# A two-layer equivariant graph network on one core: the pass by source loaded as whole runs, its weights loaded under another block, its row padded to 328 words

## The chip, the cores and the metric

One core of one Trainium2 chip runs the whole program in a single launch. The metric is the device time of one execution in microseconds; the median of three runs of the kernel before is 7179.62 us (7175.7 to 7182.31).

## What is computed

The program takes 12,500 nodes of 160 features (64 scalars and 32 vectors of three) and 200,000 edges with a source and a destination node each. Two layers of message passing follow each other. The part of the reference that the change touches is the second one, which sums over the source:

```
rhat = edge_attr / norm(edge_attr);  sh1 = sqrt(3) * rhat
w = relu(edge_feature @ W_fc1) @ W_fc2;  w0..w4 = split(w)
xs, xv = s[dst], v[dst]
out0a = w0 * xs
out0b = w3 * (einsum('emi,ei->em', xv, sh1) / sqrt(3))
out1a = (w1 * xs)[:, :, None] * sh1[:, None, :]
out1b = w2[:, :, None] * xv
out1c = w4[:, :, None] * (cross(xv, sh1[:, None, :]) / sqrt(2))
agg = segment_sum(concat(out0a, out0b, out1a, out1b, out1c), src) / 32
```

Linear maps with small weight matrices, a gate and a residual sum close the layer.

## The kernel before, in words

`program` (L2238) runs stages one after another. Each stage is a block in which the five engines have their own instruction lists and meet through semaphores; at its end all engines join in a barrier and the stage's semaphores are cleared (L89 to L92), and only then does the next stage begin.

The order is: `constants` (masks and ramps on POOL), `prepare_weights` (L1078: VectorE clears eight weight tiles, SP then issues 52 loads of small weight blocks, and when all have landed, VectorE scales some of them and TensorE multiplies a few pairs), `examine_destinations` (L197: SP loads the destination keys twice, shifted by one; a chain on VectorE with four steps of TensorE finds the first edge of each block of 128 nodes), `count_edges` and `rank` (each loads the source keys; their result is the place of each edge in the order of the sources), `edge_records` (L650), tables of groups, the first layer (`before_gnn0`, `edges_gnn0`, `between`), then `to_source_order`, `edges_gnn1` and `after_gnn1`.

`to_source_order` (L1764) goes through the edges in the order of the destinations, 512 at a time (440 steps), and makes for each edge one row of 325 words: a mixed part (`B_Y`, 32 words), `w4*v` (`B_W4V`, 96), the source (`B_SRC`, 1), the direction with its first component again (`B_SH`, 4 words: x, y, z, x), `w2*v` (`B_W2V`, 96), `w0*s` (`B_W0`, 64) and the dot product (`B_DOT`, 32). POOL scatters the finished rows to their places by source with four indirect DMAs of 128 rows a step (L2104).

`edges_gnn1` (L2112) is the pass by source: 488 groups of 512 rows, which lie one behind another in memory. For each group SP loads the rows into one of four buffers (L2153; partition p takes rows 4p to 4p+3). In a buffer each row has 517 words: the 325 loaded ones and behind them 96 for the cross product (`CROSS`) and 96 for the spread mixed part (`YSH`), so that a partition's four rows arrive as four runs of 1,300 bytes, 517 words apart. ScalarE makes `YSH` with twelve scaled copies of 32 columns (L2173). VectorE subtracts the block's first node from the sources (L2200), makes the halves of the cross product with four multiplications (L2202 to L2205), compares the local source with a ramp to get a matrix of zeros and ones (L2211), subtracts the halves (L2214), and adds the sums of the group before the last to a running total (L2190). TensorE adds up the rows by node with four products of 128x128 by 128x384 (L2232; each takes two passes, so eight instructions a group), whose moving operand is the stretch from `B_W2V` to the end of `YSH`, 384 words in one run. SP may load a buffer again when TensorE has finished with the group that lay in it (the wait on `summed` at L2150); VectorE may make the next matrix of zeros and ones in one of two tiles when TensorE has finished with the group two before (L2210). After each load SP issues the store of an older total (L2145), which moves data only where a block of nodes ends.

```
sp.wait_ge(summed, i - (U - 1))
sp.dma_start(row[u][:, :, 0:ROW_B], group_rows(rows_b, found[0], G1)).then_inc(in_[u], 16)
```

Of the kernel before, what the change touches and what calls it, by code (L numbers as in the profile page):

```python
# [7 lines left out]
ALU = mybir.AluOpType  # L8
# [3 lines left out]
P = 128  # L12
# [3 lines left out]
TILES = 4  # L16
# [16 lines left out]
B_Y, B_W4V, B_SRC, B_SH, B_W2V, B_W0, B_DOT, ROW_B = 0, 32, 128, 129, 133, 229, 293, 325  # L33
# [120 lines left out]
def constants(nc, C):  # L154

    ctx = ExitStack()
    with ctx:
        a = Names(nc, ctx, "const")
        done, filled, halved = a.sem("done"), a.sem("filled"), a.sem("halved")
        block = ctx.enter_context(nc.Block())  # L160

# [35 lines left out]
def examine_destinations(nc, C, dst_and_end, cols, nb, n_edges, count, unsorted):  # L197
# [9 lines left out]
    with ctx:  # L207
# [870 lines left out]
def prepare_weights(nc, C, Wd, Wn):  # L1078
# [3 lines left out]
    with ctx:  # L1082
        a = Names(nc, ctx, "weights")
        l2 = {k: a.sb(f"l2{k}", [96, 96]) for k in ("sa", "sc", "va", "vc")}
        l3s, l3v = a.sb("l3s", [96, MS]), a.sb("l3v", [96, MV])
        l2T = a.sb("l2T", [96, 4 * 96])
        tps, mps = a.ps("t"), a.ps("m")
        zeroed, loaded, scaled, tr, ev, mm = (a.sem(s) for s in ("zeroed", "loaded", "scaled", "tr", "ev", "mm"))
        block = ctx.enter_context(nc.Block())
        loads = []  # L1090
        for i, m in enumerate(("Ws_l1_a", "Ws_l1_c", "Ws_sc_a", "Ws_sc_c")):
            loads.append((Wn["s0"][0:MS, i * MS:(i + 1) * MS], Wd["L0_gnn_" + m][:, :]))
        for i, m in enumerate(("Wv_l1_a", "Wv_l1_c", "Wv_sc_a", "Wv_sc_c")):
            for c in range(3):
                loads.append((Wn["v0"][c * MV:(c + 1) * MV, i * 96 + c * MV:i * 96 + (c + 1) * MV], Wd["L0_gnn_" + m][:, :]))

        loads.append((Wn["fc1_0"][0:ATTR0, :], Wd["L0_gnn_W_fc1"][:, :]))
        for j in range(2):
            loads.append((Wn["fc1_1"][j * 64:(j + 1) * 64, j * 64:(j + 1) * 64], Wd["L1_gnn_W_fc1"][:, :]))
            for to, of, n in ((0, 0, 160), (160, 192, MV), (192, 160, MV)):  # L1100
                loads.append((Wn["fc2_1"][j * 64:(j + 1) * 64, j * WN1 + to:j * WN1 + to + n], Wd["L1_gnn_W_fc2"][:, of:of + n]))

        for to, of, n in ((0, 0, MS), (MS, 2 * MS, MV), (MS + MV, MS, MS), (2 * MS + MV, 2 * MS + MV, MV)):
            loads.append((Wn["fc2_0"][0:H0, to:to + n], Wd["L0_gnn_W_fc2"][:, of:of + n]))
        for k, m in (("sa", "Ws_l2_a"), ("sc", "Ws_l2_c"), ("va", "Wv_l2_a"), ("vc", "Wv_l2_c")):
            loads.append((l2[k][:, :], Wd["L0_gnn_" + m][:, :]))
        loads.append((l3s[:, :], Wd["L0_gnn_Ws_l3"][:, :]))
        loads.append((l3v[:, :], Wd["L0_gnn_Wv_l3"][:, :]))
        loads.append((Wn["s1"][0:MS, 0:96], Wd["L1_gnn_W_skip0"][:, :]))
        loads.append((Wn["s1"][0:MS, 96:96 + MS], Wd["L1_gnn_W_nl0"][:, :]))  # L1110
        for i, m in enumerate(("W_skip1", "W_nl1")):
            for c in range(3):
                loads.append((Wn["v1"][c * MV:(c + 1) * MV, i * 96 + c * MV:i * 96 + (c + 1) * MV], Wd["L1_gnn_" + m][:, :]))
        loads.append((Wn["outs"][0:96, :], Wd["L1_gnn_W_out_s"][:, :]))
        for c in range(3):
            for k, of in (("outv_2", MS), ("outv_4", MS + MV)):
                loads.append((Wn[k][c * MV:(c + 1) * MV, c * MV:(c + 1) * MV], Wd["L1_gnn_W_out_v"][of:of + MV, :]))
        for j in range(2):
            loads.append((Wn["outv_1"][j * 64:(j + 1) * 64, j * MV:(j + 1) * MV], Wd["L1_gnn_W_out_v"][0:MS, :]))
# [26 lines left out]
        @block.tensor  # L1146
        def _(pe):
            pe.wait_ge(loaded, 16 * len(loads))
            for i, k in enumerate(("sa", "sc", "va", "vc")):
                last = nc.tensor.transpose(tps[0:96, i * 96:(i + 1) * 96], l2[k][:, :], C["ident"][0:96, 0:96])  # L1150
            last.then_inc(tr, 1)
            pe.wait_ge(ev, 1)
            at = 0
            for i, w, n in ((0, l3s, MS), (1, l3s, MS), (2, l3v, MV), (3, l3v, MV)):
                last = nc.tensor.matmul(mps[0:96, at:at + n], l2T[:, i * 96:(i + 1) * 96], w[:, :], start=True, stop=True)
                at += n
            last.then_inc(mm, 1)
# [1173 lines left out]
```

## Time and profile before

| | |
|---|---|
| runs | 7179.62 us median (7175.7 to 7182.31) |
| the profiled execution | 7209.19 us, span 7207.6 us |
| granted TensorE clock, mean | 0.971 |
| TensorE busy | 6638.1 us (92%) |
| VectorE busy | 5884.2 us (82%) |
| ScalarE busy | 4706.9 us (65%) |
| POOL busy | 3687.2 us (51%) |

How to read it: the span runs from the first to the last instruction of one execution that the hardware profiler recorded. Engines are PE (TensorE; PEld is its weight load), DVE (VectorE), ACT (ScalarE), POOL (GpSimd) and SP; "SPq" is SP's instruction queue, where DMAs are issued. A matmul's end is modelled and overlaps the next one's start, as do the recorded spans of VectorE and ScalarE, so that the distance from one start to the next says more than a duration. L2232 is line 2232 of the kernel; in brackets stands what ended the idle time before an instruction.

### The profile page before, as it was taken

The page shows a single profiled execution, that of the slowest core. Times are in us where ns is not written, and L with a number is a line of the kernel's source. Part 1 is how long each engine was busy: PE and PEld are TensorE (multiplying, and loading weights), DVE is VectorE, ACT ScalarE, POOL GpSimd, SP SyncE. Part 2 cuts the span into 40 slices and gives each one's busy share as a digit, 9 for nine tenths or more (in the row PEclk, how much of TensorE's full clock was granted, in tenths as well). Part 3 has the DMA queues.
Part 4 walks back from the last instruction along what each step waited for, and adds up shares of the span by engine and source line. Part 5 has one row for each costly group of instructions (what it writes and reads, how often), then busy time and mean ns, then how long its engine had stood idle before and what let it go on. Part 6 is the DMA issues. An engine that isn't in the chain of part 4 may idle for free. (4 is left out here: it accounts for less than half of the span.)

```text
span 7207.6 us, 170928 instructions
## 1 busy us (share of the span) xinstructions
PE 6638.1 (92%) x30921; PEld 4564.2 (63%) x30921; DVE 5884.2 (82%) x15737; ACT 4706.9 (65%) x17656; POOL 3687.2 (51%) x4040
## 2 busy tenths in 40 slices
PE   3929899999999999898999999999999799999998
PEld 1306555555555555577888888888888455554557
DVE  5767688888888888655777777777777799999996
ACT  1934577777777777554555555555555699999994
POOL 0004677777777777633777777777777200000002
PEclk8969899999999999899999999999999899999999
DMA  0034333333333333865666666666665588888888
GB/s 22 0 113 112 76 74 77 79 79 81 83 84 85 87 87 88 62 164 168 195 191 188 190 184 186 183 186 179 182 178 142 149 252 252 251 252 247 250 247 272
DMA packets 1104908, 1077.63 MB, mean 150 GB/s; under 512 B 403728, under 2 KB 1012532, under 8 KB 1104140
## 3 DMA queue, kind: packets, MB, share of 16 engines
q1 hardware_dynamic: 910748, 622.46, 32.9%
q0 software_dynamic: 194096, 454.49, 21.4%
q14 instruction: 46, 0.38, 0.0%
q8 instruction: 18, 0.29, 0.0%
HBM read 716.62 MB, written 622.92 MB: 186 GB/s over the span
## 5 line engine op out<-in xcount | busy, mean ns | idle before, releaser
L1601 POOL DMA_INDIRECT edge_gath<-x,edge_src x1760 | 1701.1, 967 | 614.6 <-issue 543.7
L2104 POOL DMA_INDIRECT rows_by_source<-route_row,route_at x1760 | 1712.3, 973 | 573.7 <-issue 527.7
L2232 PE MATMUL edge_a<-edge_row,edge_hot 128*128 128x384 f32 x3904 | 1334.8, 495 | 85.5 <-ACT edge_row L2173 77.8
L2173 ACT ACTIVATE edge_row<-edge_row 128x32 f32<-128x32 f32 x5856 | 1271.6, 307 | 145.2 <-DMA edge_row<-rows_by_source 141.9
L1739 PE MATMUL edge_a<-edge_msg,edge_hot 128*128 128x384 f32 x3520 | 1269.4, 504 | 0.7 <-DVE edge_acc L1676 0.7
L2232 PEld LDWEIGHTS edge_a<-edge_row,edge_hot 128*128 128x128 f32 x3904 | 701.8, 189 | 717.9 <-issue 266.6
L1739 PEld LDWEIGHTS edge_a<-edge_msg,edge_hot 128*128 128x128 f32 x3520 | 639.7, 192 | 705.5 <-issue 354.4
L1632 ACT ACTIVATE edge_msg<-edge_ws,edge_ids 128x64 f32<-128x64 f32 x3520 | 882.7, 335 | 1.1 <-DVE edge_ws L1711 1.1
L1500 POOL DMA_DIRECT2D out<-node_out x98 | 53.0, 541 | 1489.8 <-DVE node_out L1438 1454.4
L2056 PE MATMUL route_w<-all_fc,route_hid 128*128 128x224 f32 x3520 | 744.0, 354 | 0.3
L1755 PEld LDWEIGHTS edge_w<-all_fc,edge_hid 100*128 100x128 f32 x3520 | 604.4, 192 | 157.1 <-ACT edge_hid L1640 42.0
L1755 PE MATMUL edge_w<-all_fc,edge_hid 100*128 100x192 f32 x3520 | 654.4, 329 | 33.6 <-ACT edge_hid L1640 33.6
L2056 PEld LDWEIGHTS route_w<-all_fc,route_hid 128*128 128x128 f32 x3520 | 631.9, 190 | 11.7 <-issue 11.7
L1640 ACT ACTIVATE edge_hid<-edge_h 100x512 f32<-100x512 f32 x440 | 262.4, 596 | 540.4 <-PE edge_h L1749 540.4
L1621 ACT ACTIVATE edge_scaled<-edge_gath,edge_ids 128x160 f32<-128x160 f32 x1760 | 608.3, 418 | 0.1
L2033 PE MATMUL route_n<-route_node,route_hotT 128*128 128x160 f32 x3520 | 585.5, 309 | 0.0
L1676 DVE SCALAR_TENSOR_TENSOR edge_acc<-edge_acc,all_table,edge_a 128x384 f32<-128x384 f32 x880 | 536.0, 609 | 19.5 <-PE edge_a L1739 12.9
L1920 ACT ACTIVATE route_hid<-route_f 128x256 f32<-128x256 f32 x440 | 168.8, 384 | 573.1 <-PE route_f L2020 554.8
L1927 ACT COPY route_near<-route_n 128x640 f32<-128x640 f32 x440 | 304.5, 692 | 353.3 <-PE route_n L2033 342.9
L1891 DVE TENSOR_TENSOR route_w1x<-route_w,route_near 128x256 f32<-128x256 f32 x440 | 186.9, 425 | 397.9 <-PE route_w L2056 397.9
L1749 PE MATMUL edge_h<-edge_eT,all_fc 10*100 10x512 f32 x880 | 490.6, 637 | 21.1 <-DMA edge_eT<-in_ea10T 21.1
L2033 PEld LDWEIGHTS route_n<-route_node,route_hotT 128*128 128x128 f32 x3520 | 490.6, 190 | 28.9 <-issue 0.2
(276 smaller groups left out, 12190.3 us busy)
## 6 DMA issues: line engine op xcount, KB each, us to landing
edge_row<-rows_by_source SPq DMA_DIRECT2D x488, 650.0 KB
agg<-edge_acc SPq DMA_DIRECT2D x1368, 192.0 KB
route_node<-mixed SPq DMA_DIRECT2D x880, 80.0 KB
route_feat<-in_feat SPq DMA_DIRECT2D x880, 64.0 KB
node_agg<-agg SPq DMA_DIRECT2D x196, 192.0 KB
edge_gath<-x,edge_src POOLq DMA_INDIRECT x1760
rows_by_source<-route_row,route_at POOLq DMA_INDIRECT x1760
kept<-node_x POOLq DMA_DIRECT2D x98, 176.0 KB
```

The lines of the kernel that those rows point to most:

```text
L1601: pool.indirect_dma_start(out=gath[u % SLOTS][:, j, :], out_offset=None, in_=x1, in_offset=bass.IndirectOffsetOnAxis(ap=src[u][:, j:j + 1] ...
L1621: last_ = nc.scalar.activation(gsc[u % 2][:, j, :], gath[u % SLOTS][:, j, :], ACT.Copy, scale=ids[u][:, j, R_EA:R_EA + 1])
L1632: last_ = nc.scalar.activation(msg[u % 2][:, j, 96 * (c + 1):96 * (c + 1) + MS], ws[u % 2][:, j, :], ACT.Copy, scale=ids[u][:, j, R_EA + 1 ...
L1676: nc.vector.scalar_tensor_tensor(acc[at][:, h, :], prev, table[:, 2, bass.ds(i * 2 + h, 1)], aps[h][:, 0:AGG0], ALU.mult, ALU.add).then_in ...
L1739: last_ = nc.tensor.matmul(aps[h][:, 0:AGG0], hot[v][:, 2 * h + j, :], msg[v][:, 2 * h + j, :], start=j == 0, stop=j == 1)
L1749: nc.tensor.matmul(hps[0:H0, :], Wn["fc1_0"][0:ATTR0, :], eT[u][:, :], start=True, stop=True).then_inc(fc1, 1)
L1755: last_ = nc.tensor.matmul(wps[v][:, j * W_STRIDE:j * W_STRIDE + WN0], hid[0:H0, j * P:(j + 1) * P], Wn["fc2_0"][0:H0, :], start=True, sto ...
L2033: last_ = nc.tensor.matmul(nps[:, j * W_STRIDE:j * W_STRIDE + D], hotT[v][:, j * P:(j + 1) * P], node[u][:, j // 2, :], start=True, stop=True)
L2056: last_ = nc.tensor.matmul(wps[:, j * W_STRIDE:j * W_STRIDE + WN1], hid[v][:, (j // 2) * P:(j // 2 + 1) * P], Wn["fc2_1"][:, (j % 2) * WN1 ...
L2104: pool.indirect_dma_start(out=rows_b, out_offset=bass.IndirectOffsetOnAxis(ap=at[u][:, j:j + 1], axis=0), in_=row[u][:, j, :], in_offset=N ...
L2173: last_ = nc.scalar.activation(triple(u, YSH)[:, j, c, :], row[u][:, j, B_Y:B_Y + MV], ACT.Copy, scale=direction(u, c, c + 1)[:, j, :])
L2232: last_ = nc.tensor.matmul(aps[u][:, 0:AGG1], hot[v][:, j, :], row[u][:, j, B_W2V:WIDE], start=j == 0, stop=j == TILES - 1)
```

## The change

Three things are done at once.

In the pass by source a buffer becomes one flat run of words: first the four rows of a partition as they lie in memory (4 x 328 words), then four pieces of 192 words for what is made on chip (`CROSS` and `YSH`). The load writes one run of 5,248 bytes per partition. TensorE's moving operand becomes two runs of 192 words, one in the row and one in the made piece. VectorE's four multiplications become two, for which the direction gets a fifth word (x, y, z, x, y); the subtraction becomes two instructions; the subtraction of the block's first node goes into the comparison, which becomes a `scalar_tensor_tensor`. The three components of the cross product come out in another order, which the weights `outv_4` follow.

The row by source grows from 325 to 328 words: the fifth word of the direction and two words of padding, which VectorE clears once in each of the eight row buffers of `to_source_order`.

The 52 weight loads are issued by SP in `examine_destinations`, behind its two loads of keys; the eight clears go to `constants`, on VectorE; the rest of `prepare_weights` stands after `rank`. The tiles of six small weights become tiles of the whole program.

```
-B_Y, B_W4V, B_SRC, B_SH, B_W2V, B_W0, B_DOT, ROW_B = 0, 32, 128, 129, 133, 229, 293, 325
+B_Y, B_W4V, B_SRC, B_SH, B_W2V, B_W0, B_DOT, B_END, ROW_B = 0, 32, 128, 129, 134, 230, 294, 326, 328
@@ constants
+        @block.vector
+        def _(dve):
+            for k in ("s1", "v0", "v1", "fc1_1", "fc2_1", "outv_1", "outv_2", "outv_4"):
+                nc.vector.memset(Wn[k][:, :], 0.0).then_inc(cleared, 1)
+            dve.wait_ge(cleared, 8)
@@ examine_destinations
             sp.dma_start(keys[:, :], dst_and_end[0:e_pad].rearrange("(p c) -> p c", p=P)).then_inc(loaded, 16)
             sp.dma_start(after[:, :], dst_and_end[1:e_pad + 1].rearrange("(p c) -> p c", p=P)).then_inc(loaded, 16)
+            for to, of in loads:
+                sp.dma_start(to, of).then_inc(weights_in, 16)
@@ prepare_weights
-        @block.sync
-        def _(sp):
-            sp.wait_ge(zeroed, 8)
-            for to, of in loads:
-                sp.dma_start(to, of).then_inc(loaded, 16)
+        idle(C, block.scalar, block.gpsimd, block.sync)
         @block.vector
         def _(dve):
-            for k in ("s1", "v0", "v1", "fc1_1", "fc2_1", "outv_1", "outv_2", "outv_4"):
-                nc.vector.memset(Wn[k][:, :], 0.0).then_inc(zeroed, 1)
-            dve.wait_ge(loaded, 16 * len(loads))
+            dve.wait_ge(loaded, 16 * n_loads)
...
@@ to_source_order
+            for x in row:
+                nc.vector.memset(x[:, :, B_END:ROW_B], 0.0).then_inc(filled, 1)
...
-                nc.scalar.copy(row[u][:, :, B_SRC:B_SRC + 5], ids[u][:, :, R_SRC:R_SRC + 5]).then_inc(tail_ready, 1)
+                nc.scalar.copy(row[u][:, :, B_SRC:B_SRC + 6], ids[u][:, :, R_SRC:R_SRC + 6]).then_inc(tail_ready, 1)
...
+            pool.wait_ge(filled, U)
@@ edges_gnn1
-    CROSS, YSH, WIDE = ROW_B, ROW_B + 96, ROW_B + 192
+    CROSS, YSH, MADE = 0, 96, 192
+    ROWS = TILES * ROW_B
-        row = [a.sb(f"row{i}", [P, TILES, WIDE]) for i in range(U)]
+        room = [a.sb(f"row{i}", [P, 2 * (ROWS + TILES * MADE)]) for i in range(U)]
+        row = [x[:, 0:ROWS].rearrange("p (j w) -> p j w", j=TILES) for x in room]
+        own = [x[:, ROWS:ROWS + TILES * MADE].rearrange("p (j w) -> p j w", j=TILES) for x in room]
...
+        def message(u, j):
+
+            first, second = j * ROW_B + B_W2V, ROWS + j * MADE
+            return room[u][:, first:2 * second - first].rearrange("p (t w) -> p t w", t=2)[:, :, 0:MADE]
...
-                sp.dma_start(row[u][:, :, 0:ROW_B], group_rows(rows_b, found[0], G1)).then_inc(in_[u], 16)
+                sp.dma_start(row[u], group_rows(rows_b, found[0], G1)).then_inc(in_[u], 16)
...
-                nc.vector.tensor_tensor(local[v][:, :], row[u][:, :, B_SRC], table[:, 1, bass.ds(i, 1)].to_broadcast([P, TILES]),
-                                        ALU.subtract).then_inc(local_ready, 1)
-                nc.vector.tensor_tensor(left[v][:, :, 0:2, :], wv[:, :, 1:3, :], bcast(direction(u, 2, 4), 3, MV), ALU.mult)
-                nc.vector.tensor_tensor(right[v][:, :, 1:3, :], wv[:, :, 0:2, :], bcast(direction(u, 2, 4), 3, MV), ALU.mult)
-                nc.vector.tensor_tensor(left[v][:, :, 2, :], wv[:, :, 0, :], bcast(direction(u, 1, 2)[:, :, 0], 2, MV), ALU.mult)
-                nc.vector.tensor_tensor(right[v][:, :, 0, :], wv[:, :, 2, :], bcast(direction(u, 1, 2)[:, :, 0], 2, MV), ALU.mult)\
-                    .then_inc(halves_ready, 1)
-                dve.wait_ge(local_ready, i + 1)
+                nc.vector.tensor_tensor(left[v][:, :, :, :], wv, bcast(direction(u, 1, 4), 3, MV), ALU.mult)
+                nc.vector.tensor_tensor(right[v][:, :, :, :], wv, bcast(direction(u, 2, 5), 3, MV), ALU.mult).then_inc(halves_ready, 1)
...
-                nc.vector.tensor_tensor(hot[v][:, :, :], bcast(C["node_ramp"][:, :], 1, TILES), bcast(local[v][:, :], 2, P),
-                                        ALU.is_equal).then_inc(hot_ready, 1)
+                nc.vector.scalar_tensor_tensor(hot[v][:, :, :], bcast(C["node_ramp"][:, :], 1, TILES), table[:, 1, bass.ds(i, 1)],
+                                               bcast(row[u][:, :, B_SRC], 2, P), ALU.add, ALU.is_equal).then_inc(hot_ready, 1)
                 dve.wait_ge(halves_ready, i + 1)
-                nc.vector.tensor_tensor(triple(u, CROSS), left[v][:, :, :, :], right[v][:, :, :, :], ALU.subtract).then_inc(crossed, 1)
+                out = triple(own[u], CROSS)
+                nc.vector.tensor_tensor(out[:, :, 0:2, :], left[v][:, :, 0:2, :], right[v][:, :, 1:3, :], ALU.subtract)
+                nc.vector.tensor_tensor(out[:, :, 2, :], left[v][:, :, 2, :], right[v][:, :, 0, :], ALU.subtract).then_inc(crossed, 1)
...
-                    last_ = nc.tensor.matmul(aps[u][:, 0:AGG1], hot[v][:, j, :], row[u][:, j, B_W2V:WIDE],
+                    last_ = nc.tensor.matmul(aps[u][:, 0:AGG1].rearrange("p (t w) -> p t w", t=2), hot[v][:, j, :], message(u, j),
                                              start=j == 0, stop=j == TILES - 1)
@@ program
-        constants(nc, C)
-        prepare_weights(nc, C, Wd, Wn)
-        examine_destinations(nc, C, A["dst_and_end"], cols, nb, n_edges, counts[1], unsorted)
+        weights_in = a.sem("weights_in")
+        loads = weight_loads(Wd, Wn)
+        constants(nc, C, Wn)
+        examine_destinations(nc, C, A["dst_and_end"], cols, nb, n_edges, counts[1], unsorted, loads, weights_in)
         count_edges(nc, C, "count_src", A["src"], cols, nb, total, counts[0])
         rank(nc, C, "rank_src", A["src"], cols, nb, pos_b, total, counts[0])
+        prepare_weights(nc, C, Wn, weights_in, len(loads))
```

`weight_loads` lists the same 52 loads that `prepare_weights` listed.

## Rows read from the trace of the kernel before

**Rows 1.** Groups by line, all engines; busy, mean, idle before and its releasers

```profile
L2104 POOL DMA_INDIRECT rows_by_source<-route_row,route_at x1760 | 1712.3, 973 | 573.7 <-issue 527.7 <-ACT route_row L1958 19.2 <-ACT route_row L1965 16.2
L1601 POOL DMA_INDIRECT edge_gath<-x,edge_src x1760 | 1701.1, 967 | 614.6 <-issue 543.7 <-ACT edge_src L1613 70.9
L2232 PE MATMUL edge_a<-edge_row,edge_hot 128*128 128x384 f32 x3904 | 1334.8, 495 | 85.5 <-ACT edge_row L2173 77.8 <-DVE edge_acc L2190 2.1 <-issue 1.3
...
L2200 DVE TENSOR_TENSOR edge_local<-edge_row,all_table 128x4 f32<-128x4 f32 x488 | 75.9, 156 | 32.7 <-DMA edge_row<-rows_by_source 26.8 <-issue 3.3
```

**Rows 2.** Windows: the pass by source, and two loads of keys with little else moving

```profile
core 0: us, PE busy (x) PEld busy (x) DVE busy (x) ACT busy (x) POOL busy (x), PEclk, DMA share, GB/s
5668.00:7050.00 1382.00, 1334.28 (x3904) 701.81 (x3904) 1349.69 (x3903) 1271.57 (x5856) 0.00 (x0) 1.00 0.83 249
43.40:48.90 5.50, 0.00 (x0) 0.00 (x0) 0.07 (x1) 0.00 (x0) 0.00 (x0) 1.00 0.79 292
```

**Rows 3.** Line 2200, VectorE's first instruction of each group: ns, first and last start

```profile
L2200 DVE TENSOR_TENSOR edge_local<-edge_row,all_table x488: 146/154/165, 5668.4 to 7045.1; 128x4 f32<-128x4 f32 x163
```

**Rows 4.** Timeline, pass by source: start, duration; one group on VectorE and a load

```profile
6215.63 0.41 DVE L2202 TENSOR_TENSOR edge_left<-edge_row 128x256 f32<-128x256 f32 x1
6215.91 0.57 SPq L2153 DMA_DIRECT2D edge_row<-rows_by_source  x1
6215.97 0.41 DVE L2203 TENSOR_TENSOR edge_right<-edge_row 128x256 f32<-128x256 f32 x1
6216.30 0.28 DVE L2204 TENSOR_TENSOR edge_left<-edge_row 128x128 f32<-128x128 f32 x1
6216.51 0.28 DVE L2205 TENSOR_TENSOR edge_right<-edge_row 128x128 f32<-128x128 f32 x1
6216.71 0.68 DVE L2211 TENSOR_TENSOR edge_hot<-all_node_ramp,edge_local 128x512 f32<-128x512 f32 x1
...
6217.31 0.55 DVE L2214 TENSOR_TENSOR edge_row<-edge_left,edge_right 128x384 f32<-128x384 f32 x1
6217.78 0.60 DVE L2190 SCALAR_TENSOR_TENSOR edge_acc<-edge_acc,all_table,edge_a 128x384 f32<-128x384 f32 x1
...
6218.30 0.15 DVE L2200 TENSOR_TENSOR edge_local<-edge_row,all_table 128x4 f32<-128x4 f32 x1
...
6221.05 0.15 DVE L2200 TENSOR_TENSOR edge_local<-edge_row,all_table 128x4 f32<-128x4 f32 x1
```

**Rows 5.** Timeline, pass by source: TensorE inside one group

```profile
6378.36 2.84 PE L2232 MATMUL edge_a<-edge_row,edge_hot 128*128 128x384 f32 x8
```

**Rows 6.** Timeline, start of the pass by source: SP's first loads, ScalarE's first four groups

```profile
5664.04 18.45 SPq L2153 DMA_DIRECT2D edge_row<-rows_by_source  x7
5668.33 10.29 ACT L2173 ACTIVATE edge_row<-edge_row 128x32 f32<-128x32 f32 x48 [37.77 <-DMA edge_row<-rows_by_source]
```

**Rows 7.** Timeline, start of the program: first and last weight load, examination, next block

```profile
8.01 0.22 DVE L1130 MEMSET all_s<- 128x192 f32 x1 [8.01 <-PEq L92]
...
9.77 0.61 SPq L1125 DMA_DIRECT2D all_s<-in_L_gnn_Ws_l_a  x1
...
32.47 3.90 SPq L1125 DMA_DIRECT2D all_outv<-in_L_gnn_W_out_v  x8
37.91 0.22 DVE L1137 TENSOR_SCALAR all_s<-all_s 64x128 f32<-64x128 f32 x1 [28.17 <-DMA all_outv<-in_L_gnn_W_out_v]
...
42.61 0.36 SPq L232 DMA_DIRECT2D examine_keys<-in_dst_and_end  x1
...
64.83 0.26 DVE L300 TENSOR_TENSOR all_count<-examine_lower_row 128x98 f32<-128x98 f32 x1
66.02 0.33 SPq L338 DMA_DIRECT2D count_src_keys<-in_src  x1
```

**Rows 8.** Line 461: a moving operand whose columns lie 392 bytes apart

```profile
L461 PE MATMUL rank_src_ranks<-rank_src_base,all_ident x8: 1064/1066/1227, 147.8 to 154.1; 128*128 128x490 f32 x8
```

**Rows 9.** Window inside these eight instructions: columns as in rows 2

```profile
149.00:150.00 1.00, 1.00 (x2) 0.42 (x2) 0.00 (x0) 0.00 (x0) 0.00 (x0) 0.50 0.00 0
```

More of the change, by code:

```diff
@@ L151, in settle, with constants @@
     eng.sem_inc(C["settled"], 1)
-def constants(nc, C):
+def constants(nc, C, Wn):
     ctx = ExitStack()
@@ L194, in _, with examine_destinations @@
             pool.wait_ge(done, 8)
-def examine_destinations(nc, C, dst_and_end, cols, nb, n_edges, count, unsorted):
+def examine_destinations(nc, C, dst_and_end, cols, nb, n_edges, count, unsorted, loads, weights_in):
     e_pad, nb1, width = P * cols, nb + 1, 512
@@ L1075, in _, with weight_loads, prepare_weights @@
                 pool.wait_ge(stx[u], 32 * times(u, nb))
-def prepare_weights(nc, C, Wd, Wn):
+def weight_loads(Wd, Wn):
+    loads = []
+    for i, m in enumerate(("Ws_l1_a", "Ws_l1_c", "Ws_sc_a", "Ws_sc_c")):
+        loads.append((Wn["s0"][0:MS, i * MS:(i + 1) * MS], Wd["L0_gnn_" + m][:, :]))
+    for i, m in enumerate(("Wv_l1_a", "Wv_l1_c", "Wv_sc_a", "Wv_sc_c")):
+        for c in range(3):
+            loads.append((Wn["v0"][c * MV:(c + 1) * MV, i * 96 + c * MV:i * 96 + (c + 1) * MV], Wd["L0_gnn_" + m][:, :]))
+    loads.append((Wn["fc1_0"][0:ATTR0, :], Wd["L0_gnn_W_fc1"][:, :]))
+    for j in range(2):
+        loads.append((Wn["fc1_1"][j * 64:(j + 1) * 64, j * 64:(j + 1) * 64], Wd["L1_gnn_W_fc1"][:, :]))
+        for to, of, n in ((0, 0, 160), (160, 192, MV), (192, 160, MV)):
+            loads.append((Wn["fc2_1"][j * 64:(j + 1) * 64, j * WN1 + to:j * WN1 + to + n], Wd["L1_gnn_W_fc2"][:, of:of + n]))
+    for to, of, n in ((0, 0, MS), (MS, 2 * MS, MV), (MS + MV, MS, MS), (2 * MS + MV, 2 * MS + MV, MV)):
+        loads.append((Wn["fc2_0"][0:H0, to:to + n], Wd["L0_gnn_W_fc2"][:, of:of + n]))
+    for k, m in (("sa", "Ws_l2_a"), ("sc", "Ws_l2_c"), ("va", "Wv_l2_a"), ("vc", "Wv_l2_c")):
+        loads.append((Wn["l2" + k][0:96, :], Wd["L0_gnn_" + m][:, :]))
+    loads.append((Wn["l3s"][0:96, :], Wd["L0_gnn_Ws_l3"][:, :]))
+    loads.append((Wn["l3v"][0:96, :], Wd["L0_gnn_Wv_l3"][:, :]))
+    loads.append((Wn["s1"][0:MS, 0:96], Wd["L1_gnn_W_skip0"][:, :]))
+    loads.append((Wn["s1"][0:MS, 96:96 + MS], Wd["L1_gnn_W_nl0"][:, :]))
+    for i, m in enumerate(("W_skip1", "W_nl1")):
+        for c in range(3):
+            loads.append((Wn["v1"][c * MV:(c + 1) * MV, i * 96 + c * MV:i * 96 + (c + 1) * MV], Wd["L1_gnn_" + m][:, :]))
+    loads.append((Wn["outs"][0:96, :], Wd["L1_gnn_W_out_s"][:, :]))
+    for c in range(3):
+        for k, at, of in (("outv_2", c, MS), ("outv_4", (c + 1) % 3, MS + MV)):
+            loads.append((Wn[k][at * MV:(at + 1) * MV, c * MV:(c + 1) * MV], Wd["L1_gnn_W_out_v"][of:of + MV, :]))
+    for j in range(2):
+        loads.append((Wn["outv_1"][j * 64:(j + 1) * 64, j * MV:(j + 1) * MV], Wd["L1_gnn_W_out_v"][0:MS, :]))
+    return loads
+def prepare_weights(nc, C, Wn, loaded, n_loads):
     ctx = ExitStack()
@@ L1083, in prepare_weights @@
         a = Names(nc, ctx, "weights")
-        l2 = {k: a.sb(f"l2{k}", [96, 96]) for k in ("sa", "sc", "va", "vc")}
-        l3s, l3v = a.sb("l3s", [96, MS]), a.sb("l3v", [96, MV])
         l2T = a.sb("l2T", [96, 4 * 96])
         tps, mps = a.ps("t"), a.ps("m")
-        zeroed, loaded, scaled, tr, ev, mm = (a.sem(s) for s in ("zeroed", "loaded", "scaled", "tr", "ev", "mm"))
+        scaled, tr, ev, mm = (a.sem(s) for s in ("scaled", "tr", "ev", "mm"))
         block = ctx.enter_context(nc.Block())
-        loads = []
@@ L1091, in prepare_weights @@
[L1091 to L1117, printed above, removed]
@@ L1147, in _ @@
         def _(pe):
-            pe.wait_ge(loaded, 16 * len(loads))
+            pe.wait_ge(loaded, 16 * n_loads)
             for i, k in enumerate(("sa", "sc", "va", "vc")):
-                last = nc.tensor.transpose(tps[0:96, i * 96:(i + 1) * 96], l2[k][:, :], C["ident"][0:96, 0:96])
+                last = nc.tensor.transpose(tps[0:96, i * 96:(i + 1) * 96], Wn["l2" + k][0:96, :], C["ident"][0:96, 0:96])
             last.then_inc(tr, 1)
@@ L1153, in _ @@
             at = 0
-            for i, w, n in ((0, l3s, MS), (1, l3s, MS), (2, l3v, MV), (3, l3v, MV)):
-                last = nc.tensor.matmul(mps[0:96, at:at + n], l2T[:, i * 96:(i + 1) * 96], w[:, :], start=True, stop=True)
+            for i, w, n in ((0, "l3s", MS), (1, "l3s", MS), (2, "l3v", MV), (3, "l3v", MV)):
+                last = nc.tensor.matmul(mps[0:96, at:at + n], l2T[:, i * 96:(i + 1) * 96], Wn[w][0:96, :], start=True, stop=True)
                 at += n
@@ L2172, in step @@
                     for c in range(3):
-                        last_ = nc.scalar.activation(triple(u, YSH)[:, j, c, :], row[u][:, j, B_Y:B_Y + MV], ACT.Copy,
+                        last_ = nc.scalar.activation(triple(own[u], YSH)[:, j, c, :], row[u][:, j, B_Y:B_Y + MV], ACT.Copy,
                                                      scale=direction(u, c, c + 1)[:, j, :])
@@ L2194, in step @@
                 v = u % 2
-                wv = triple(u, B_W4V)
+                wv = triple(row[u], B_W4V)
                 dve.wait_ge(in_[u], k * 16 + 16)
```

18 lines of the change are left out of this document (8 added, 10 removed).

## The prediction

> **What bounds the kernel now.** I read the groups by line first, to see which stages the change can reach. In `to_source_order` POOL's scatters follow one another without a real pause: 1,760 of them at 973 ns busy with 573.7 us between them, nearly all "issue" [rows 1], make (1712.3 + 573.7) / 1760 = 1.30 us each, 2,286 us together. POOL hardly ever waits for another engine there (46 us at most), so its own pace sets that stage. Next I took the window of the pass by source [rows 2]: 1,382 us in which TensorE is busy for 1334, VectorE for 1350 and ScalarE for 1272, at the full granted clock, with the DMA engines at 0.83. Three engines look full, so busy time does not tell which one sets the pace; distances between starts do. VectorE begins its 488 groups from 5668.4 to 7045.1 us [rows 3]: (7045.1 - 5668.4) / 487 = 2.827 us a group. Inside one group its instructions start 0.34, 0.33, 0.21, 0.20, 0.60, 0.47 and 0.52 us apart, 2.67 from 6215.63 to 6218.30, and the small subtraction adds 0.07 to 0.08; from there to the next such start it is 2.75 [rows 4]. No gap stands in brackets there. So VectorE needs **2.74** and gets 2.827; the missing 0.083 are waits, of which (26.8 / 488) 0.055 are for the rows to land [rows 1]. TensorE's eight instructions of a group take 2.84 with the modelled end of the last (485 to 495 ns, [rows 1]), so (2.84 - 0.49) / 7 = 0.336 from start to start and 8 x 0.336 = **2.68** a group [rows 5]. ScalarE does four groups in 10.29 us [rows 6], **2.57** each. VectorE is the bound, by 0.06 over TensorE and 0.17 over ScalarE.
>
> A fourth limit is the ring of four buffers. SP issues a load at 6215.91; VectorE then stands at that group less two and starts on it at 6221.05, 5.14 later [rows 4]. A buffer's round is 4 x 2.827 = 11.31 us, so from VectorE's start to the next issue into the same buffer it is 11.31 - 5.14 = 6.17. The first load of the stage, issued at 5664.04, was there for ScalarE at 5668.33 [rows 6]: a landing takes 4.29 with nothing ahead of it. Slack is therefore under 5.14 - 4.29 = 0.85 a round.
>
> **Weights.** The stage's block runs from 8.01 to the start of the next at 42.61 [rows 7]: 34.60 us, and nearly all of it is SP issuing 52 loads from 9.77 to 32.47 + 3.90 = 36.37, 26.60 us, with the last landing at 37.91. After the change the examination starts at 8.01. SP issues its two key loads (0.42 each from the start of one to the next) and then the 52, to 8.01 + 0.85 + 26.60 = 35.46. VectorE's chain takes from 42.61 to 64.83 + 0.26, 22.48 us, and ends at 30.49; now SP ends last, not VectorE. From the chain's end to the next block's first issue it was 66.02 - 65.09 = 0.93, so that block starts at 36.39 instead of 66.02: **-29.63**. What is left of `prepare_weights` then stands by itself behind `rank`: from 37.91 to 42.61, **+4.70**, barrier included; nothing lies beside it. Net **-24.9**. Ends: were the 52 issues held until the keys have landed, 5.3 us more; were they no longer than VectorE's chain, 5.0 less: -20 to -30. The clears (0.22 us for one of 192 columns, eight of them to 9.75, [rows 7]) go beside POOL's constants, under which VectorE now sits idle for 8.01 us: nothing; 1.8 us without that cover.
>
> **Row of 328 words.** A scatter of rows costs POOL the same whatever the row: 967 ns for rows of 640 bytes, 973 for 1,300 [rows 1]; 12 bytes more are some 0.1 ns, 0.2 us in all. ScalarE copies 24 words for 20, VectorE writes the same words at other steps, both under POOL's pace. The eight clears of the padding (0.22 each at most, as above) lie beside the first loads' landing (4.29, [rows 6]), and POOL's added wait for them ends before its first scatter can have a finished row: nothing; 1.8 us if that cover were gone.
>
> **Pass by source, VectorE.** Out go the small subtraction (0.07), the four multiplications (0.34 + 0.33 + 0.21 + 0.20) and the single subtraction (0.47). In come two multiplications of 384 columns, priced like the subtraction of 384, 0.47 each, and a subtraction in two parts, 256 and 128 columns, 0.34 + 0.20. The comparison of 512 columns takes on the subtraction: it stays at 0.60 if that is free; scaled from the running total, the same kind of instruction, it would be 0.52 x 512 / 384 = 0.69. The total's step is 0.05 above a plain one of 384 columns (0.52 to 0.47), so I take **0.66** [rows 4]. Sum: 0.47 + 0.47 + 0.66 + 0.34 + 0.20 + 0.52 = **2.66** (2.60 to 2.69) instead of 2.74. One wait goes with the small subtraction; it cost no gap. The comparison still waits for TensorE two groups back, and behind it stand only VectorE's subtraction and total.
>
> **TensorE and ScalarE.** ScalarE's twelve copies write elsewhere, 2.57 as before. The moving operand comes in two runs of 192 words; no row shows that form. The nearest has its columns 392 bytes apart: eight instructions of 490 columns start (154.1 - 147.8) / 7 = 0.90 apart [rows 8] at a granted clock of 0.50 [rows 9], 1.2 GHz, where 0.336 x 490 / 384 x 2 = 0.86 would be expected from [rows 5]: at most 5% more for a break at every column. For one break I take nothing, so 2.68; the ends are 2.68 and 2.82.
>
> **Loads.** 249 GB/s at a share of 0.83 are 300 GB/s per full share; the key loads, with 1,570 words a partition in one run, move 292 at 0.79, 370 [rows 2]. So runs of 5,248 bytes should take the share from 0.83 to about 0.83 x 300 / 370 = 0.67 and leave the landing at 4.29 or a little under. SP's issue should fall from 0.57 [rows 4] to the 0.36 of a load with one run per partition [rows 7]; SP waits either way.
>
> The Trainium skill (DMA: Bandwidth & Descriptors, Specifications) has it that transfers run at line rate from 512 bytes on; by that, 1,300-byte runs would already be as good as 5,248-byte ones. The rows differ by 370 to 300, though with other traffic beside the second; the price of the rule is worked out as the second rival.
>
> **Sum.** VectorE 2.66 and TensorE 2.68 are now level. Of the 0.083 of waits I keep 0.03 above the longer one, since the rows arrive with less DMA time in the way but two level engines wait for each other through two tiles: 2.71 a group. (2.827 - 2.71) x 488 = **-57**. With the weights -57 - 25 = **-82**. The profiled execution took 7209.2 us and would take 7127. The median of the runs is 29.6 lower, at 7179.6, and the difference is carried over: **7098**.
>
> **Rivals.** First, *better than level* (chance 0.20): the comparison stays at 0.60 and TensorE, always with a group in hand, loses less at a group's start. For it: VectorE's floor would be 2.60 and ScalarE's is 2.57. Against it: the total's step is above a plain one. At 2.64, 0.187 x 488 = 91, with the weights 116: 7064.
>
> Second, *the landing takes over* (0.20): one long run per partition lands no sooner, the buffers' ring binds. With 6.17 for the rest of the round and a landing between 4.29 and 5.14, say 4.7, it gives (4.7 + 6.17) / 4 = 2.72, and with the waits of now (0.07 to 0.08) 2.79: 18 us, with the weights 43: 7137. For it: even a bare landing gives (4.29 + 6.17) / 4 = 2.62, close to the other limits, and DMA is the main releaser of VectorE now [rows 1]. Against it: [rows 2]. The skill's rule above would lead here.
>
> Third, *slower* (0.04): the break in the moving operand costs TensorE time at each instruction. The weights' 25 us are 0.05 a group; it turns slower when TensorE's period passes 2.88, at 0.02 us a break. At 0.04 it is 8 x 0.376 + 0.03 = 3.04 a group, +104 - 25: 7259. Against it: [rows 8] show some 5% for breaks at every column.
>
> Fourth, *the pass doesn't move* (0.06): a wait that I don't see keeps 2.83 a group. Then the weights alone count, 0 to 25 us: 7155 to 7180.
>
> **Numbers.** The forecast has 0.50 and its own range of 7078 to 7118 (period 2.68 to 2.75, weights 20 to 30). The range of 7060 to 7150 takes in that, the landing, and most of the first rival; left out are the third and fourth and two fifths of the first, 0.18. A measurement of this kernel can tell 0.2%, 14 us, from no change: faster are the forecast, the first two rivals and half of the fourth, 0.93; within it the other half, 0.03; slower 0.04.
>
> **What would show it.** Right: the next block's first SP issue near 36.4 us, with SP's last weight load before it and not VectorE's chain; some 4.7 us of weights behind `rank`; VectorE's distance between groups near 2.71, its comparison near 0.74 long; the DMA share near 0.67; TensorE's steps still at 0.336. The step on the level engines is wrong if that distance is below 2.66 or above 2.75; the one on the loads if the share stays above 0.75; the one on the break if TensorE's steps grow. The whole is wrong if the scatters' pace moves off 1.30 us.

## The result, and the profile after

The changed kernel takes **7143.51 us** (median of 5 runs, 7140.25 to 7148.91), the kernel before, beside it, 7182.31: a ratio of 0.9947, with a 95% interval of 0.9933 to 0.9962. That is 38.8 us less, where 82 were forecast; it lies inside the range, near the number of the second rival (7137). The profiled executions, 7209.2 before and 7140.9 after, lie 68.3 apart: the profile of before was 27 us above its own median and the one after 2.6 below. So what follows goes by stages and by distances inside them, and sums go by medians.

**The weights.** The timeline of the kernel after, at the program's start and behind `rank`: start, duration, engine.

```profile
7.88 0.38 SPq L239 DMA_DIRECT2D examine_keys<-in_dst_and_end  x1
...
30.46 0.26 DVE L309 TENSOR_TENSOR all_count<-examine_lower_row 128x98 f32<-128x98 f32 x1
31.48 3.90 SPq L242 DMA_DIRECT2D all_outv<-in_L_gnn_W_out_v  x8
36.49 0.36 SPq L347 DMA_DIRECT2D count_src_keys<-in_src  x1
...
393.38 0.22 DVE L1142 TENSOR_SCALAR all_s<-all_s 64x128 f32<-64x128 f32 x1 [4.67 <-PEq L92]
...
398.04 0.33 SPq L690 DMA_DIRECT2D records_way<-in_ea  x1
```

VectorE's chain ends at 30.72, SP's last weight load at 31.48 + 3.90 = 35.38, and the next block begins at 36.49, where it began at 66.02 [rows 7]. What is left of the weights stands by itself from 393.38 to 398.04, 4.66 us. The net is 36.49 - 66.02 + 4.66 = -24.9.

**The pass by source.** The groups by line, VectorE's first instruction of a group by its line (duration least, median and most; first and last start; releasers with us and times), and the pass as a window:

```profile
L2112 POOL DMA_INDIRECT rows_by_source<-route_row,route_at x1760 | 1712.3, 973 | 573.0 <-issue 519.6 <-ACT route_row L1965 34.5 <-ACT route_row L1972 10.7
L2246 PE MATMUL edge_a<-edge_row,edge_hot 128*128 128x384 f32 x3904 | 1310.8, 491 | 91.8 <-DVE edge_acc L2205 47.7 <-ACT edge_row L2188 40.8
```

```profile
L2216 DVE TENSOR_TENSOR edge_left<-edge_row x488: 549/559/673, 5625.6 to 6984.8; 128x384 f32<-128x384 f32 x163
its engine sat idle before it (us, times) until:
  DMA edge_row<-rows_by_source: 51.9, 98
```

```profile
5625.00:6990.00 1365.00, 1310.68 (x3904) 711.80 (x3904) 1311.04 (x2927) 1269.50 (x5856) 0.00 (x0) 1.00 0.77 254
```

The scatters keep their pace, (1712.3 + 573.0) / 1760 = 1.30 us. The pass goes at (6984.8 - 5625.6) / 487 = **2.791** us a group against 2.827 [rows 3], 18 us in all. Against [rows 1] VectorE's waits for the rows have doubled, 26.8 to 51.9 us, although the DMA engines work less (0.83 to 0.77, [rows 2]) at about the same GB/s (249 and 254). One whole group on VectorE, and a load of SP's, from the timeline:

```profile
6203.42 0.56 DVE L2216 TENSOR_TENSOR edge_left<-edge_row 128x384 f32<-128x384 f32 x1 [0.77 <-DMA edge_row<-rows_by_source]
6203.52 0.33 SPq L2168 DMA_DIRECT2D edge_row<-rows_by_source  x1
6203.89 0.55 DVE L2218 TENSOR_TENSOR edge_right<-edge_row 128x384 f32<-128x384 f32 x1
6204.36 0.75 DVE L2222 SCALAR_TENSOR_TENSOR edge_hot<-all_node_ramp,all_table,edge_row 128x512 f32<-128x512 f32 x1
6205.02 0.42 DVE L2227 TENSOR_TENSOR edge_row<-edge_left,edge_right 128x256 f32<-128x256 f32 x1
6205.36 0.29 DVE L2228 TENSOR_TENSOR edge_row<-edge_left,edge_right 128x128 f32<-128x128 f32 x1
6205.56 0.61 DVE L2205 SCALAR_TENSOR_TENSOR edge_acc<-edge_acc,all_table,edge_a 128x384 f32<-128x384 f32 x1
6206.08 0.56 DVE L2216 TENSOR_TENSOR edge_left<-edge_row 128x384 f32<-128x384 f32 x1
```

The distances 0.47, 0.47, 0.66, 0.34, 0.20 and 0.52 are those of the forecast, and 6206.08 - 6203.42 = **2.66** is the sum it gave. So VectorE needs 0.08 less a group and gets 0.036 of it; its waits grew from 0.083 to 2.791 - 2.66 = 0.131. The first line shows such a wait: 0.77 us until the rows landed.

ScalarE, which needs only 2.57 us a group [rows 6], waits for the rows longer than VectorE does, in both kernels (before, then after; from the groups by line):

```profile
L2173 ACT ACTIVATE edge_row<-edge_row 128x32 f32<-128x32 f32 x5856 | 1271.6, 307 | 145.2 <-DMA edge_row<-rows_by_source 141.9
L2188 ACT ACTIVATE edge_row<-edge_row 128x32 f32<-128x32 f32 x5856 | 1269.5, 307 | 129.2 <-DMA edge_row<-rows_by_source 125.0
```

### The profile page after: what moved, and what is told of

Same layout as the page of the kernel before. It is cut to its first block and busy times, and to the rows that moved or that the text cites. A ratio compares the mean times of both kernels' runs of the same rounds, so it can differ in the third digit from the quotient of the medians.

```text
span 7139.3 us, 169479 instructions
## 1 busy us (share of the span) xinstructions
PE 6600.1 (92%) x30921; PEld 4564.5 (64%) x30921; DVE 5855.5 (82%) x14769; ACT 4706.0 (66%) x17656; POOL 3686.9 (52%) x4040
## 5 line engine op out<-in xcount | busy, mean ns | idle before, releaser
L2112 POOL DMA_INDIRECT rows_by_source<-route_row,route_at x1760 | 1712.3, 973 | 573.0 <-issue 519.6
L2246 PE MATMUL edge_a<-edge_row,edge_hot 128*128 128x384 f32 x3904 | 1310.8, 491 | 91.8 <-DVE edge_acc L2205 47.7
```

The lines of the kernel that those rows point to most:

```text
L2112: pool.indirect_dma_start(out=rows_b, out_offset=bass.IndirectOffsetOnAxis(ap=at[u][:, j:j + 1], axis=0), in_=row[u][:, j, :], in_offset=N ...
L2246: last_ = nc.tensor.matmul(aps[u][:, 0:AGG1].rearrange("p (t w) -> p t w", t=2), hot[v][:, j, :], message(u, j), start=j == 0, stop=j == T ...
```

## The experiments

The theory after the result: VectorE's chain is shorter as priced, but the ring of four buffers now sets the pace, because a load is issued only when its buffer comes free, and some landings take too long for it. Its rival: the rows are not what is short, and the loss arises between VectorE and TensorE through the two tiles of each.

**Eight buffers, on the changed kernel.** The rooms become overlapping slices of one tile, as a room's second half is never written; the loops' first rounds go with the new number:

```
-    U = UNROLL
+    U = LONG_UNROLL
-        room = [a.sb(f"row{i}", [P, 2 * (ROWS + TILES * MADE)]) for i in range(U)]
+        SIZE = ROWS + TILES * MADE
+        rooms = a.sb("row", [P, (U + 1) * SIZE])
+        room = [rooms[:, i * SIZE:(i + 2) * SIZE] for i in range(U)]
```

> The changed kernel with eight row buffers in the pass by source instead of four. Theory (ring): VectorE's own period is 2.66 us and the 0.13 above it in the changed kernel (2.791) are landings that come too late for four buffers; with eight, VectorE's distance between groups falls to 2.66 to 2.70, its waits for the rows go from 52 us to under 10, and the time is some 54 us under the changed kernel, near 7090. Rival (two tiles): VectorE and TensorE, now level, wait for each other through the two tiles of zeros and ones; then the distance stays at 2.76 to 2.80 and the time at 7130 to 7145.

Measured: 7081.43 us (7075.05 to 7089.76), ratio 0.9859 (0.9843 to 0.9874). VectorE's first instruction of a group by its line, 2218 in this kernel, and its releaser:

```profile
L2218 DVE TENSOR_TENSOR edge_left<-edge_row x488: 542/551/564, 5625.5 to 6923.9; 128x384 f32<-128x384 f32 x163
...
  DMA edge_row<-rows_by_source: 4.6, 2
```

(6923.9 - 5625.5) / 487 = 2.666: VectorE runs at its own 2.66, and its waits for rows fall from 51.9 us to 4.6. The two tiles of each are still two, so the rival falls. The same constant makes the totals and TensorE's result tiles eight instead of four, and its loop bodies twice as long, so this run alone does not say that the row buffers are what counts. The trace of the changed kernel says it: against 2.66 a group it loses 63.8 us in the pass, and 61.9 of them lie in 165 groups that VectorE begins within 0.15 us of the landing of their rows.

**Eight buffers, on the kernel before**, by the new constant and the loops' first rounds alone; here too the totals and TensorE's result tiles become eight with it.

> The kernel before with eight row buffers instead of four and nothing else. Theory (ring): its VectorE needs 2.744 and gets 2.827; with eight buffers 2.745 to 2.77, 28 to 40 us less, near 7147, about what the whole change gained. Rival (two tiles): the 0.083 stay and the time stays within 10 us of 7182.

Measured: 7148.85 us, ratio 0.9956 (0.9942 to 0.997).

```profile
L2200 DVE TENSOR_TENSOR edge_local<-edge_row,all_table x488: 142/145/164, 5652.3 to 6989.1; 128x4 f32<-128x4 f32 x163
...
  DMA edge_row<-rows_by_source: 4.3, 1
```

The period is (6989.1 - 5652.3) / 487 = 2.745, the 2.74 that the prediction read as VectorE's need [rows 4]. So the ring already cost the kernel before its 0.08, and more buffers alone, 30.9 us, bring most of what the whole change brought (38.8).

**Four runs again.** The rows lie 336 words apart in the buffer, so the load has four runs of 1,312 bytes a partition; all else is the changed kernel.

```
+    APART = ROW_B + 8
+    ROWS = TILES * APART
```

> The changed kernel, but with the four rows of a partition 336 words apart in the buffer, so that they arrive in four runs of 1,312 bytes; all else as changed. Theory (ring): landings as in the kernel before (4.65 us on average against 4.40), so more of them late: a distance of 2.80 to 2.85 between groups and a time 5 to 30 us over the changed kernel. Rival (long runs spread the landings): the landings of the changed kernel reach from 3.5 to 5.8 us, those of the kernel before from 4.2 to 6.2 but mostly near 4.5; if the long run itself makes the late ones, four runs give 2.70 to 2.78 and a time 5 to 40 us under the changed kernel.

Measured: 7151.36 us (7149.71 to 7154.42), ratio 0.9958 (0.9944 to 0.9972).

```profile
L2217 DVE TENSOR_TENSOR edge_left<-edge_row x488: 544/551/560, 5632.9 to 6994.6; 128x384 f32<-128x384 f32 x163
...
  DMA edge_row<-rows_by_source: 47.9, 104
```

```profile
5632.00:7000.00 1368.00, 1315.63 (x3904) 711.40 (x3904) 1315.03 (x2927) 1269.87 (x5856) 0.00 (x0) 1.00 0.82 253
```

The DMA share is back at 0.82, the period is (6994.6 - 5632.9) / 487 = 2.796 and the waits are 47.9: the long run takes load off the DMA engines and brings no time that these intervals can tell from none. The rival, by which four runs would be faster, falls; the theory's 2.80 is missed by 0.004, and its 5 to 30 us are met by the medians alone (7.9). By the landing events the landings lie closer together again: the fastest hundredth is at 3.97 us here against 3.50 with the long run, the slowest tenth begins at 5.02 against 5.38, and the mean is 4.56 against 4.40. So a smaller slow tail at a higher mean gives the same period.

**The weights alone**, on the kernel before.

> The kernel before with the weights part of the change alone. Theory: the next block's first issue at 36.4 instead of 66.0 us and 4.7 us of weights behind the ranks: 25 us less, near 7157, ratio 0.9965; the pass by source as before, 2.82 to 2.84 a group. Rival: something later eats it (the records or the tables wait for what the weights no longer hide), 0 to 10 us less.

Measured: 7154.76 us, ratio 0.9963 (0.995 to 0.9977), 25.0 us below the 7179.77 beside it (the interval of the ratio reaches from 17 to 36 us), as the timeline says.

```profile
L2205 DVE TENSOR_TENSOR edge_local<-edge_row,all_table x488: 146/153/165, 5627.1 to 7000.9; 128x4 f32<-128x4 f32 x163
```

The pass keeps (7000.9 - 5627.1) / 487 = 2.821 a group.

**VectorE's instructions of before**, in the changed kernel: the small subtraction, four multiplications, one subtraction and the plain comparison come back, the padded row, the long run and the weights stay.

> The changed kernel with VectorE's instructions of the kernel before in the pass by source (the small subtraction, four multiplications, one comparison, one subtraction); long runs, padded row and weights as changed. Theory (ring): VectorE needs 2.744 again, landings stay at 4.40 us on average with the same spread; 2.79 to 2.82 a group, so within 15 us of the changed kernel: VectorE's shorter chain brings little while four buffers hold it. Rival (VectorE is the bound): the 0.084 less of VectorE's chain is what the pass gained; without it the distance goes back to 2.83 or more and the time up by 20 us or more.

Measured: 7153.71 us, ratio 0.9964 (0.9951 to 0.9978).

```profile
L2217 DVE TENSOR_TENSOR edge_local<-edge_row,all_table x488: 155/168/381, 5620.1 to 6995.4; 128x4 f32<-128x4 f32 x163
...
  DMA edge_row<-rows_by_source: 31.8, 70
```

The period, (6995.4 - 5620.1) / 487 = 2.824, is that of the weights alone, 2.821, to 0.003: once more no gain from the long run. It is 0.004 past the upper end of what the ring theory expected, and the medians lie 10 us apart where it expected under 15; the rival's 2.83 and 20 us are not reached either, so this run alone would not decide. VectorE's shorter chain, 0.08 a group by itself, brings 2.824 - 2.791 = 0.033 of it.

**Twice the stores.** Each finished total goes to a second tensor too, which nobody reads; nothing is left out.

```
-                sp.dma_start(agg[bass.ds(to, 1), :, :].rearrange("g p f -> p (g f)"), acc[u][:, :], cond=to != 0)\
-                    .then_inc(acc_out[u], 16)
+                for of in (agg, spare):
+                    sp.dma_start(of[bass.ds(to, 1), :, :].rearrange("g p f -> p (g f)"), acc[u][:, :], cond=to != 0)\
+                        .then_inc(acc_out[u], 16)
```

> The changed kernel with every store of a finished total issued twice in the pass by source, the second time to a tensor that nobody reads. Theory (stores in the queue make landings late): 98 more stores of 192 KB, each some 0.5 us of DMA time; loads with a store near land later still, the late groups rise from 166 of 488 and the time by 20 to 50 us. Rival (the loads make themselves late, each behind the one before): the time moves by less than 10 us.

Measured: 7195.04 us (7187.55 to 7209.86), ratio 1.0026 (1.0015 to 1.0038), 51.5 above the changed kernel.

```profile
L2217 DVE TENSOR_TENSOR edge_left<-edge_row x488: 551/558/637, 5625.4 to 7035.9; 128x384 f32<-128x384 f32 x163
...
  DMA edge_row<-rows_by_source: 99.9, 142
```

The period is (7035.9 - 5625.4) / 487 = 2.896 and the waits for rows double; the mean landing goes from 4.40 to 4.73 us. So more stores in the loads' own queue make the loads late, and the time moves by 51.5 us, 1.5 more than the theory's most, where the rival allowed 10. Two things are not told apart here. The DMA share rose with the stores too, from 0.77 to 0.81 (before: 0.83), and with the 98 stores that move data the other, empty ones were issued twice as well. The landing events of the changed kernel point the same way: loads during which a store's packets move take 4.38 us (median of 205), the others 3.99. But the slowest tenth begins at 5.38 in both sets, so late loads need no store, and the rival's cause may be at work beside the stores: the third of the loads that were issued with the most of their predecessor's flight still ahead take 5.09 us (median), the third with the least 3.91. What a pass without the stores would take was not tried.

**Eight buffers and the subtraction on POOL.** POOL, idle in this pass, subtracts the first node from the four source columns; the comparison becomes a plain one.

```
+                nc.gpsimd.tensor_tensor(local[u % 4][:, :], row[u][:, :, B_SRC], table[:, 1, bass.ds(i, 1)].to_broadcast([P, TILES]),
+                                        ALU.subtract).then_inc(local_ready, 1)
...
+                dve.wait_ge(local_ready, i + 1)
+                nc.vector.tensor_tensor(hot[v][:, :, :], bcast(C["node_ramp"][:, :], 1, TILES), bcast(local[u % 4][:, :], 2, P),
+                                        ALU.is_equal).then_inc(hot_ready, 1)
```

> Eight buffers, and the subtraction of the block's first node on POOL, so that VectorE's comparison is a plain two-tensor instruction again. If the comparison's price is the 0.055 that the chain shows, VectorE needs 2.60 to 2.61 and the distance between groups is 2.61 to 2.64, 12 to 27 us under the run with eight buffers alone, unless TensorE's 2.68 holds; then it stays at 2.66 to 2.68. If POOL's small instruction gets in VectorE's way, VectorE's instructions grow and the time rises.

Measured: 7050.49 us (7047.82 to 7057.37), ratio 0.9817 (0.9804 to 0.9831).

```profile
L2228 DVE TENSOR_TENSOR edge_left<-edge_row x488: 548/1029/1032, 5632.2 to 6900.9; 128x384 f32<-128x384 f32 x163
```

The period is (6900.9 - 5632.2) / 487 = 2.605, 0.061 less than with eight buffers alone, and the time is 30.9 us less, a little beyond the 12 to 27 expected. TensorE's 2.68 did not hold it.

**The same with four buffers** is what tells the ring and VectorE's chain apart.

> The changed kernel with the subtraction on POOL but four buffers. VectorE's chain is 0.055 shorter still (2.60). Theory (ring): four buffers hold the pass, the distance between groups stays at 2.76 to 2.79 and the time within 12 us of the changed kernel. Rival (VectorE is the bound): the distance falls by the 0.055, 27 us less, near 7117.

Measured: 7141.94 us (7139.5 to 7143.19), ratio 0.9946 (0.9932 to 0.996).

```profile
L2228 DVE TENSOR_TENSOR edge_left<-edge_row x488: 544/557/639, 5623.9 to 6982.3; 128x384 f32<-128x384 f32 x163
its engine sat idle before it (us, times) until:
  DMA edge_row<-rows_by_source: 68.1, 126
```

(6982.3 - 5623.9) / 487 = 2.789, against 2.791 without POOL. The same saving on VectorE brings 0.002 a group with four buffers and 0.061 with eight; what VectorE no longer computes, it waits, and the recorded gaps grow from 51.9 to 68.1 us.

**Eight buffers, and weights issued by two engines.** SP issues every other weight load, ScalarE the rest.

```
-            for to, of in loads:
+            for to, of in loads[0::2]:
...
+        @block.scalar
+        def _(act):
+            for to, of in loads[1::2]:
+                act.dma_start(to, of).then_inc(weights_in, 16)
```

> Eight buffers, and every second of the 52 weight loads issued by ScalarE instead of SP. If SP's issuing is what ends the examination's block, the next block's first issue moves from 36.5 to 31.4 to 32.5 us, when VectorE's chain ends; the time falls by some 5 us, within what two medians can tell. If the descriptors are made one after the other for both queues, it stays at 36.

Measured: 7073.19 us, ratio 0.9851 (0.9836 to 0.9866), 8.2 us below eight buffers alone, with intervals that overlap. The timeline at the program's start tells more than the medians:

```profile
30.53 0.26 DVE L314 TENSOR_TENSOR all_count<-examine_lower_row 128x98 f32<-128x98 f32 x1
31.74 0.35 SPq L352 DMA_DIRECT2D count_src_keys<-in_src  x1
```

The next block begins 36.49 - 31.74 = 4.75 us sooner, 0.95 behind VectorE's chain: SP's issuing had ended the examination, as the prediction said. The Trainium skill (DMA: Bandwidth & Descriptors, Issuing engines are not separate DMA queues) has it that issuing from several engines saves the sequencer's time alone, usually small beside the transfers. The trace agrees on what is saved; with 52 small loads in a row it is 4.75 us of path.

**All together**: eight buffers, the subtraction on POOL, two issuing engines.

> Eight buffers, the subtraction on POOL and the weight loads on two queues together. The parts lie in different stages and add up: some 5 us under the run with the subtraction on POOL (7050), near 7045, ratio 0.981; VectorE's distance between groups 2.60 to 2.62, next block's first issue at 31.7 us.

Measured: **7045.94 us** (7040.05 to 7055.93), ratio 0.9815 (0.9801 to 0.9829): the fastest version here, 97.6 us below the changed kernel. Its last step, from 7050.49, is within the scatter of the runs.

```profile
L2233 DVE TENSOR_TENSOR edge_left<-edge_row x488: 547/1029/1034, 5621.5 to 6890.4; 128x384 f32<-128x384 f32 x163
...
  DMA edge_row<-rows_by_source: 4.1, 2
```

The period is (6890.4 - 5621.5) / 487 = 2.606. Which engine bounds the pass now was not settled: VectorE's distances add up to 2.60 (the last timeline below), TensorE's timeline shows 39 matmuls without a gap in 12.89 us, (12.89 - 0.49) / 38 = 0.326 from start to start and 2.61 for eight, and ScalarE's 2.57 is close.

```profile
6199.55 12.89 PE L2264 MATMUL edge_a<-edge_row,edge_hot 128*128 128x384 f32 x39
```

## Why the prediction was right and wrong

**Weights: right.** -24.9 forecast; -24.9 by the timeline, -25.0 by the run with nothing else (that its median agrees so closely is luck, at an interval of 17 to 36). Which engine ends the block was right too, as splitting the issues showed.

**Row of 328 words: right.** The scatters' pace is 1.30 us before and after. The 967 ns that I set beside them for rows of 640 bytes are those of a gather, though, not of a scatter [rows 1].

**VectorE's instructions: right.** 2.66 forecast, 2.66 read, the comparison's step 0.66 included (0.75 long, forecast near 0.74).

**The break in TensorE's operand: right**, it costs nothing that the traces show: TensorE's shortest steps are 0.322 us with the operand in one run, before, and in two, after. TensorE's own need was read too high: I took 2.68 from the one group of [rows 5], as if its steps of 0.336 were the shortest. With eight buffers and POOL's help the pass runs at 2.606, so the need is no more than that. TensorE was not level with VectorE, and the reason I gave for waits that stay ("two level engines wait for each other through two tiles") was not what happened.

**Loads: wrong.** The share was to fall to 0.67 and fell to 0.77. SP's issue did fall, from 0.57 to 0.33. By the landing events of the two traces the mean time from issue to landing fell too, from 4.65 to 4.40 us, but not to "4.29 or a little under", and its spread grew: the fastest hundredth went from 4.16 to 3.50, the slowest tenth begins at 5.38 instead of 5.02. The fast end goes with the long run in every trace (3.48 to 3.72 with one run, 3.97 to 4.16 with four); the slow end less clearly, as the run with the weights alone, with four runs of 1,300 bytes, has it at 5.29.

**The step that failed** is "Of the 0.083 of waits I keep 0.03 above the longer one". Those waits were the ring's, as eight buffers showed on either kernel, and above VectorE's 2.66 they grew to 0.131. The period came out at 2.791 instead of 2.71, (2.791 - 2.71) x 488 = 39.5 us of the 7143.51 - 7098 = 45.5 that are missing; the other 6 are within the scatter of the two medians. The prediction named the ring and its slack of 0.85, and counted it at the old period and against a bare landing, as if a load always met an empty queue. At VectorE's 2.66 its own numbers leave 4 x 2.66 - 6.17 = 4.47 for a landing, and a third of the landings take longer.

It also counted the round from VectorE's start, though the round need not pass through VectorE. A buffer comes free when TensorE is done, and TensorE waits for ScalarE's copies as well as for VectorE. In the changed kernel TensorE begins 161 groups after a wait (over 0.40 us from the instruction before), 76 us in all; 99% of these begin within 0.35 us of the end of ScalarE's last copy and 1% within 0.35 us of VectorE's last subtraction. (The groups by line name VectorE's total, L2205, for part of it; but the total that TensorE waits for was made 5.4 us earlier.) In the kernel before, 73 of 78 us of such waits are ScalarE's. With eight buffers, on the changed kernel, 99% of all groups begin within 0.35 us of VectorE's last subtraction. Added up from the events of the trace, the round through ScalarE is 4.40 for the landing, 0.02 to ScalarE's start, 2.65 for its copies to the end of the last, 0.23 to TensorE, 2.79 for its eight instructions and 0.69 to the next issue: 10.78, or 2.70 a group, with no wait in it (an estimate from means and medians, with the least value for the step to TensorE). That is above VectorE's 2.66. In the kernel before it is 4.65 + 0.02 + 2.65 + 0.23 + 2.82 + 0.72 = 11.09, or 2.77, above its 2.74. So VectorE was not the bound that it was taken for, and shortening its chain shortens nothing in that round. It still brought 0.033 (2.824 to 2.791), as VectorE's 2.74 lay close to the round's 2.77.

This is the mechanism of the second rival, whose period (2.79), gain in the pass (18 us) and sum (-43 us, 38.8 measured) are what was found. That its 2.79 is hit to the last digit is luck: it took 4.7 for a landing and 0.07 to 0.08 for waits, and the landing was shorter and the waits longer. What chose between forecast and rival stood in the trace of before: 0.055 of the 0.083 were waits for the rows, and 77.8 of TensorE's 85.5 us of idle time ended with ScalarE [rows 1].

The Trainium skill (DMA: Bandwidth & Descriptors, Specifications) puts line rate at 512 bytes and up, and by it the long run should bring nothing. For the time that is so: back at four runs of 1,312 bytes the period is 2.796 to 2.791. For the DMA engines' share it is not, 0.82 to 0.77.

Not shown: why landings spread more with the long run, and how much of the lateness the stores make. That more of them make it worse is shown by doubling.

## What to carry to other kernels

When an engine's chain in a pipelined loop is shortened, work out the ring of its loads again for the new period: from one landing to the next through the engines that free the buffer, with landings and their spread under the loop's own traffic and not with a landing on an empty queue. If the engine already waits for its loads, try a deeper ring first: here eight buffers for four brought 31 us before the change and 62 after it, and a further cut of VectorE's work brought nothing that can be told with four buffers (1.6) and 31 with eight. A lower DMA share or a lower mean landing is no gain by itself.

## What the runs showed of the hardware beyond that

VectorE's recorded durations can't always be read as its needs. The timeline of the version with eight buffers and POOL's subtraction:

```profile
6200.94 1.03 DVE L2228 TENSOR_TENSOR edge_left<-edge_row 128x384 f32<-128x384 f32 x1
6201.41 1.03 DVE L2230 TENSOR_TENSOR edge_right<-edge_row 128x384 f32<-128x384 f32 x1
6201.88 1.16 DVE L2235 TENSOR_TENSOR edge_hot<-all_node_ramp,edge_local 128x512 f32<-128x512 f32 x1
6202.48 0.90 DVE L2240 TENSOR_TENSOR edge_row<-edge_left,edge_right 128x256 f32<-128x256 f32 x1
6202.81 0.76 DVE L2241 TENSOR_TENSOR edge_row<-edge_left,edge_right 128x128 f32<-128x128 f32 x1
6203.02 1.08 DVE L2217 SCALAR_TENSOR_TENSOR edge_acc<-edge_acc,all_table,edge_a 128x384 f32<-128x384 f32 x1
6203.54 1.03 DVE L2228 TENSOR_TENSOR edge_left<-edge_row 128x384 f32<-128x384 f32 x1
```

A multiplication of 384 columns is recorded with 1.03 us instead of 0.56, yet the next one starts 0.47 later, as it did without POOL, and the comparison's step is 0.60, the plain one's [rows 4]. The work goes at the same pace while its records nearly double: only distances between starts tell what an engine needs. POOL's being at work is not enough for it: with four buffers the same instruction of POOL's runs beside the same ones of VectorE's, and VectorE's first keeps 0.557 in the median and 0.639 at most. What differs is POOL's own record of its small subtraction, 0.34 us in the median with four buffers and 2.65, longer than the period, with eight:

```profile
L2201 POOL TENSOR_TENSOR edge_local<-edge_row,all_table x488: 195/2645/2652, 5632.2 to 6898.4; 128x4 f32<-128x4 f32 x163
```

Why the two records grow together is not shown.
